# A decoder layer in float32 on one core: the product with the values moved ahead of the next pair's scores, its sums in the projections' bank, the output projection moved last

### What does this kernel compute?

```python
# attention with 256 keys and 77 grid keys, 16 heads of 64, 32 batches of 256 queries
k_new = concat([keys @ Wk.T + bk, key_grid @ Wgk.T + bgk], axis=1)     # 256 + 77 = 333 keys
v_new = concat([keys @ Wv.T + bv, key_grid @ Wgv.T + bgv], axis=1)
q = queries @ Wq.T + bq
att = einsum('bhqd,bhdk->bhqk', q, k_new) * scale
att = softmax(masked(att), axis=-1)
out = einsum('bhqk,bhkd->bhqd', att, v_new)
x = layernorm(x + out.reshape(b, nq, 1024) @ Wo.T + bo)
# before it: x = layernorm(x + linear_attention(x)); after it: a router, 8 experts, layernorm
```

### Which lines change?

In the attention stage weighted_values(j-1) comes ahead of scores(j) on PE, and writes its sums to the second half of the projections' bank (proj) rather than to score[0]. So it needs keys(j+1) to have been copied, and queries(j+1), which writes the same bank, waits until ACT and DVE have read the sums (o_ready). round_output and output_rest stand at the head of a step on ACT and DVE. On PE, transposes 2 and 3 follow each other, and the output projection comes last.

In the grid stage a tile of values has both its 512-column halves in one PSUM tensor of two banks, is taken by one addition on DVE and by one store, with 2 buffers instead of 4 half ones. In the places left out only counts and indices follow.

```diff
@@ -175,7 +176,7 @@
...
         gk_ps = [ctx.enter_context(nc.psum_tensor(f"gk_ps{i}", [P, 512], F32)) for i in range(OUTS)]
-        gv_ps = [ctx.enter_context(nc.psum_tensor(f"gv_ps{i}", [P, 512], F32)) for i in range(OUTS)]
+        gv_ps = [ctx.enter_context(nc.psum_tensor(f"gv_ps{i}", [P, XF], F32)) for i in range(VOUTS)]
         staged = [sem(f"staged{i}") for i in range(STAGES)]
...
@@ -265,10 +265,13 @@
...
 
-            def values(n, g, t, rows, i):
-                wait(pe, gv_ready, n - OUTS + 1)
-                products(gv_ps[n % OUTS][0:rows, :], part(ctx_t[g % 2], slice(t, t + rows)),
-                         part(wgv, slice(i * 512, i * 512 + 512))).then_inc(gv_full, 1)
+            def values(n, g, t, rows):
+                wait(pe, gv_ready, n - VOUTS + 1)
+                wait(pe, weights.gv_stored[n % VOUTS], 16 * (n // VOUTS))
+                for i in range(2):
+                    cols = slice(i * 512, i * 512 + 512)
+                    mm = products(gv_ps[n % VOUTS][0:rows, cols], part(ctx_t[g % 2], slice(t, t + rows)), part(wgv, cols))
+                mm.then_inc(gv_full, 1)
 
...
@@ -280,9 +283,9 @@
...
                         pe.wait_ge(stage_split, first)
-                    if done < len(tiles) and tiles[done][0] == g:
-                        _, t, rows, _, i = tiles[done]
-                        values(done, g, t, rows, i)
+                    if j % 2 == 1 and done < len(tiles) and tiles[done][0] == g:
+                        _, t, rows, _ = tiles[done]
+                        values(done, g, t, rows)
                         done += 1
...
@@ -348,12 +351,11 @@
...
             dve.wait_ge(biases_ready, 2)
-            for n, (g, t, rows, token, i) in enumerate(value_tiles()):
+            for n, (g, t, rows, token) in enumerate(value_tiles()):
                 dve.wait_ge(gv_full, n + 1)
-                wait(dve, weights.gv_stored[n % OUTS], 16 * (n // OUTS))
-                dve.tensor_tensor(weights.gv_out[0:rows, n % OUTS, :], gv_ps[n % OUTS][0:rows, :],
-                                  gv_bias[0:rows, i * 512:i * 512 + 512], ALU.add).then_inc(gv_ready, 1)
-                piece = piece_after(n)
+                dve.tensor_tensor(weights.gv_out[0:rows, n % VOUTS, :], gv_ps[n % VOUTS][0:rows, :], gv_bias[0:rows, :],
+                                  ALU.add).then_inc(gv_ready, 1)
+                piece = piece_after(n, 2)
                 if piece is not None:
...
@@ -690,7 +693,6 @@
...
                 wait(pe, masked_ready, STEPS * p + 4 * j)
-                wait(pe, o_ready, PAIRS * p + j - 1)
                 pe.wait_ge(k_ready, PAIRS * p + j + 1)
...
@@ -706,6 +708,7 @@
...
             def queries(b, j):
+                wait(pe, o_ready, PAIRS * b + j - 1)
                 pe.wait_ge(k_ready, PAIRS * b + j + 1)
...
@@ -734,11 +737,12 @@
...
                 pe.wait_ge(prob_t_ready, STEPS * b + 4 * j + 4)
+                pe.wait_ge(k_ready, min(PAIRS * b + j + 3, PAIRS * B) if isinstance(b, int) else PAIRS * b + j + 3)
                 for k in range(3):
...
                         h = 2 * j + i
-                        mm = pe.matmul(score[0][half(i), 0:S], v_s[0:rows, k, h * DK:h * DK + DK],
+                        mm = pe.matmul(proj[half(i), S:2 * S], v_s[0:rows, k, h * DK:h * DK + DK],
                                        prob_t[0:rows, i, k, :], start=(k == 0), stop=(k == 2))
...
@@ -829,6 +833,10 @@
...
                 for j in range(PAIRS):
+                    if j == 0 and route:
+                        weighted_values(p - 1, PAIRS - 1)
+                    if j > 0 and attend:
+                        weighted_values(p, j - 1)
                     if attend:
...
@@ -836,14 +844,6 @@
...
                         queries(p + 1, 0)
-                    if attend:
-                        pe.wait_ge(masked_ready, STEPS * p + 4 * j + 1)
-                    if j == 0 and route:
-                        if not attend:
-                            pe.wait_ge(o_ready, PAIRS * p - 1)
-                        weighted_values(p - 1, PAIRS - 1)
-                    if j > 0 and attend:
-                        weighted_values(p, j - 1)
                     others(p, j)
...
@@ -854,12 +854,11 @@
...
                         transposes(p, j, 2)
+                        transposes(p, j, 3)
                     if j == 0 and route:
...
                         output(p, j - 1)
-                    if attend:
-                        transposes(p, j, 3)
 
...
@@ -902,7 +901,7 @@
...
                 act.wait_ge(out_full, PAIRS * b + j + 1)
-                act.activation(o_t[0][:, :], score[0][:, 0:S], ACT.Copy).then_inc(o_rounded, 1)
+                act.activation(o_t[0][:, :], proj[:, S:2 * S], ACT.Copy).then_inc(o_rounded, 1)
 
...
@@ -942,6 +941,10 @@
...
                 for j in range(PAIRS):
+                    if j == 0 and route:
+                        round_output(p - 1, PAIRS - 1)
+                    if j > 0 and attend:
+                        round_output(p, j - 1)
                     if attend:
...
@@ -952,10 +955,6 @@
...
                         exponential(p, j, 3)
-                    if j == 0 and route:
-                        round_output(p - 1, PAIRS - 1)
-                    if j > 0 and attend:
-                        round_output(p, j - 1)
                     others(p, j)
...
@@ -1015,7 +1014,7 @@
...
                 dve.wait_ge(o_rounded, PAIRS * b + j + 1)
-                dve.tensor_tensor(o_t[1][:, :], score[0][:, 0:S], plain(o_t[0][:, :]), ALU.subtract
+                dve.tensor_tensor(o_t[1][:, :], proj[:, S:2 * S], plain(o_t[0][:, :]), ALU.subtract
                                   ).then_inc(o_ready, 1)
...
@@ -1143,6 +1142,10 @@
...
                 for j in range(PAIRS):
+                    if j == 0 and route:
+                        output_rest(p - 1, PAIRS - 1)
+                    if j > 0 and attend:
+                        output_rest(p, j - 1)
                     if attend:
...
@@ -1169,10 +1172,6 @@
...
                         weigh(p, j, 3)
-                    if j == 0 and route:
-                        output_rest(p - 1, PAIRS - 1)
-                    if j > 0 and attend:
-                        output_rest(p, j - 1)
                     if front:
...
```

More of the change, by code:

```diff
@@ L52 @@
 OUTS = 4
+VOUTS = 2
 GROUP = 6 * G
@@ L132, in split, with sems @@
                 return sb(name + "_hi", shape, F32R), sb(name + "_lo", shape, F32R)
-            def sems(name):
-                return [w.enter_context(nc.semaphore(f"{name}{i}")) for i in range(OUTS)]
+            def sems(name, n):
+                return [w.enter_context(nc.semaphore(f"{name}{i}")) for i in range(n)]
             weights = Weights(
@@ L141, in decoder_kernel @@
                 row_bias=sb("row_bias", [P, 4, C]), gk_out=sb("gk_out", [P, OUTS, GROUP]),
-                gv_out=sb("gv_out", [P, OUTS, 512]), gk_stored=sems("gk_stored"), gv_stored=sems("gv_stored"))
+                gv_out=sb("gv_out", [P, VOUTS, XF]), gk_stored=sems("gk_stored", OUTS), gv_stored=sems("gv_stored", VOUTS))
             prepare(nc, io, consts, weights, gk_dram, gv_dram)
@@ L199, in value_tiles, with piece_after @@
         def value_tiles():
[L201 to L206, removed]
+            return [(g, t, rows, c0 + t) for g, (c0, size) in enumerate(GROUPS) for t, rows in token_tiles(size)]
+        def piece_after(n, every):
+            return first + n // every if n % every == every - 1 and first + n // every < len(stages) else None
         @block.sync
@@ L243, in _ @@
                 sp.wait_ge(gv_ready, n + 1)
-                sp.dma_start(gv_dram[token:token + rows, i * 512:i * 512 + 512],
-                             weights.gv_out[0:rows, n % OUTS, :]).then_inc(weights.gv_stored[n % OUTS], 16)
-                piece = piece_after(n)
+                sp.dma_start(gv_dram[token:token + rows, :], weights.gv_out[0:rows, n % VOUTS, :]
+                             ).then_inc(weights.gv_stored[n % VOUTS], 16)
+                piece = piece_after(n, 2)
                 if piece is not None and piece + STAGES < len(stages):
@@ L328, in _ @@
                     store(n - 1)
-                piece = piece_after(n)
+                piece = piece_after(n, 4)
                 if piece is not None:
@@ L373, in _ @@
                     pool.wait_ge(gk_full, PAIRS * (g - 1))
-                    pool.wait_ge(gv_full, PAIRS * (g - 1))
+                    pool.wait_ge(gv_full, PAIRS // 2 * (g - 1))
                 stand(pool, p_stood)
@@ L618, in _ @@
                 sp.wait_ge(weights.gk_stored[i], 16 * len(range(i, n_gk, OUTS)))
-                sp.wait_ge(weights.gv_stored[i], 16 * len(range(i, n_gv, OUTS)))
+            for i in range(VOUTS):
+                sp.wait_ge(weights.gv_stored[i], 16 * len(range(i, n_gv, VOUTS)))
             load_x(0)
@@ L1332, in grid_tiles @@
 def grid_tiles():
```

(2 more changed lines are left out.)

### Where does the old version spend its time?

One profiled execution on the slowest core, in us unless ns is written; L12 is line 12 of the kernel. 1 busy time (PEld: TensorE's weight loads), 2 busy tenths in 40 slices (PEclk: granted clock), 3 DMA queues, 4 the chain that ended last, 5 costly groups with the idle time before them and its releaser, 6 DMA issues. The chain is left out here.

```text
span 2813.1 us, 65728 instructions
## 1 busy us (share of the span) xinstructions
PE 2561.1 (91%) x17680; PEld 2013.3 (72%) x17680; DVE 1731.2 (62%) x6432; ACT 1696.9 (60%) x4624; POOL 1419.2 (50%) x1429
## 2 busy tenths in 40 slices
PE   7979999999999999999999999999999999959920
PEld 6867777777777777777777777777777777649920
DVE  3446666666666666666666666666666666535556
ACT  3336666666666666666666666666666666636623
POOL 1135555555555555555555555555555555510057
PEclk9989999999999999999999999999999999979965
DMA  8531111111111111111111111111111111033146
GB/s 260 195 106 44 43 43 40 43 43 42 42 41 42 38 43 42 42 40 38 41 40 40 41 40 40 39 39 40 39 40 37 33 36 38 19 153 136 67 148 218
DMA packets 135835, 179.52 MB, mean 64 GB/s; under 512 B 56452, under 2 KB 79375, under 8 KB 133469
## 3 DMA queue, kind: packets, MB, share of 16 engines
q1 hardware_dynamic: 122588, 155.30, 18.3%
q0 software_dynamic: 6144, 12.37, 1.5%
q10 hardware_dynamic: 6912, 10.10, 1.0%
HBM read 128.38 MB, written 53.74 MB: 65 GB/s over the span
## 5 line engine op out<-in xcount | busy, mean ns | idle before, releaser
L1238 POOL TENSOR_SCALAR prob<-prob,inv_total 128x333 f32<-128x333 f32 x512 | 586.2, 1145 | 846.6 <-DVE inv_total L1008 846.5
L1002 DVE CUSTOM_DVE_ANT_0 masked<-score,mask_add 128x333 f32<-128x333 f32 x1024 | 479.4, 502 | 622.7 <-PE score L705 467.5
L892 ACT ACTIVATE prob<-masked,low 128x333 f32<-128x333 f32 x1024 | 576.9, 566 | 327.0 <-DVE low L1002 326.6
L899 ACT ACTIVATE prob_t<-prt 128x384 f32<-128x384 f32 x1024 | 475.9, 494 | 287.7 <-PE prt L728 286.0
L728 PE MATMUL prt<-consts,prob 128*128 128x128 f32 x3072 | 467.7, 275 | 20.3 <-POOL prob L1238 19.9
L741 PE MATMUL score<-prob_t,v_s 128*64 128x256 f32 (+1 forms) x3072 | 388.6, 388 | 34.1 <-DVE low L1002 33.4
L728 PEld LDWEIGHTS prt<-consts,prob 128*128 128x128 f32 x3072 | 353.8, 141 | 51.7 <-POOL prob L1238 30.4
L705 PE MATMUL score<-k_s,q_s 64*128 64x333 f32 x2048 | 360.3, 468 | 0.0
L741 PEld LDWEIGHTS score<-prob_t,v_s 128*64 128x64 f32 (+1 forms) x3072 | 198.8, 136 | 144.2 <-issue 39.6
L1212 POOL TENSOR_SCALAR mask_add<-mask_in 128x1024 bf16<-128x1024 uint8 x256 | 272.6, 1065 | 21.6
L1013 DVE TENSOR_SCALAR prob<-prob,inv_total 128x333 f32<-128x333 f32 x512 | 258.6, 505 | 18.2
(11 more groups left out here) (197 smaller groups left out, 5756.7 us busy)
## 6 DMA issues: line engine op xcount, KB each, us to landing
mask_in<-in_mask SPq DMA_DIRECT2D x128, 256.0 KB, 2.7
v_s<-gv_dram SPq DMA_DIRECT2D x64, 154.0 KB
k_s<-gk_dram SPq DMA_DIRECT2D x256, 38.5 KB, 1.8
gk_dram<-gk_out ACTq DMA_DIRECT2D x40, 231.0 KB, 3.1
gv_dram<-gv_out SPq DMA_DIRECT2D x32, 256.0 KB, 3.7
x_t_in<-in_x_t SPq DMA_DIRECT2D x32, 256.0 KB, 2.7
f_t_in<-in_f_t SPq DMA_DIRECT2D x32, 256.0 KB, 3.9
x_in<-in_x SPq DMA_DIRECT2D x32, 256.0 KB, 3.8
```

The lines of the kernel that those rows point to most:

```text
L892: act.activation(prob[:, m, 0:NK], masked[:, m, :], ACT.Exp, bias=low[:, c:c + 1], scale=-1.0, accum_out=total[:, c:c + 1]).then_inc(prob_ ...
L899: act.activation(prob_t[:, i, :, t * P:t * P + P], prt[m % 2][:, 0:PW].rearrange("p (k q) -> p k q", k=3), ACT.Copy).then_inc(prob_t_ready, 1)
L1002: dve.tensor_tensor_reduce(masked[:, m, :], score[m][:, 0:NK], mask_add[:, c % (4 * RING), :], -SCALE, 3e38, ALU.add, ALU.min, low[:, c:c ...
L1238: pool.tensor_scalar(prob[:, m, 0:NK], prob[:, m, 0:NK], inv_total[:, c:c + 1], None, ALU.mult).then_inc(pool_weighted, 1)
```

### What were the times without the change?

| | |
|---|---|
| time before, median of 3 runs | 2815.47 us (2813.52 to 2815.55) |
| profiled execution, its own time | 2815.32 us |
| its span | 2813.1 us |
| PE busy | 2561.1 us (91%) |
| PE weight loads busy | 2013.3 us (72%) |
| DVE, ACT, POOL busy | 1731.2 (62%), 1696.9 (60%), 1419.2 us (50%) |
| PE busy from 1000 to 2000 us | 972.12 us |
| PE busy from 50 to 100 us (grid stage) | 50.00 us |
| PE waits from 900 to 1629 us, ten periods: L741 for DVE low | 11.8 us, 10 times, longest 1.4 |
| the same: L728 for POOL prob | 6.3 us, 10 times, longest 0.7 |
| the same: o_proj for DVE o_t_lo | 2.2 us, 10 times, longest 0.2 |

### What did the forecast say?

TensorE was taken to hardly wait in the attention stage, so new waits add to the time: 1.2 + 0.7 + 0.4 + 1.4 = 3.7 us a period, taken as 2.8, times 31 periods, 87 us; 2900 us, range 2835 to 2950.

### Did it help?

Change in run time: +2.9%.

The change made the kernel 2.9% slower: 2895.79 us (median of 4 runs, 2895.66 to 2898.03) against 2814.49 us for the kernel before beside it. The ratio is 1.0291, 95% interval 1.0273 to 1.0309.

The account below looks back on a forecast made before the run.

Parts of the forecast that it names:

- The product with the values waits for the last copy, 0.2 us a pair, 1.6 in all.: Attention stage: only one output projection, 0.8 us, covers the last tile's copy; about 0.2 us lost in each of 8 pairs.
- Pair 3 loses 0.7 us, pair 6 0.4.: Attention stage: mask, exponential and weighting take 4.0 us, pair 3's PE work covers 3.3; pair 6, awaiting a norm, estimated 0.4.
- The stretch from pair 7 to pair 0 does not shorten, and its waits grow by 1.4.: Period's end: VectorE's work sets pair 0's transposes; one product less leaves about 1.4 us more waiting, including two 0.2 us waits.
- The change removes the wait of 1.2 us ahead of the product with the values.: Attention stage, pair 0: PE's wait of 11.8 us in ten periods, 1.2 us each, goes with the new order.
- The grid stage stays even.: Grid stage: its matmuls stay the same and run through, so its time does not change.
- Some will overlap, so 2.8 instead of 3.7.: Attention loop: added waits sum to at most 3.7 us a period; 2.8 taken for overlap, times 31 periods, 87 us.
- my undiscounted sum: Attention loop: 1.2 + 0.7 + 0.4 + 1.4 = 3.7 us a period at most, before allowing for overlap.
- The sign: Whole kernel: slower, chance 0.85, against faster 0.10 and within 0.2% 0.05.

### Why the forecast met the time, and where its steps did not

The measured outcome, 81 us slower, comes of two effects of opposite sign that meet in the same kernel. The new order of the attention stage costs far more than 81 us, and the change's edit in the grid stage gives a part back by moving VectorE's loop to another place in its program.

| | time | a period of the loop |
|---|---|---|
| before | 2814.49 us | 71.88 us |
| grid stage's part alone | 2748.01 us (ratio 0.9756) | 69.42 us |
| the same, with 62 semaphore increments that nothing waits for, ahead of VectorE's loop | 2813.94 us (ratio 1.0002) | 71.79 us |
| attention stage's part alone | 2997.05 us (ratio 1.0655) | 77.6 us |
| the whole change | 2895.79 us (ratio 1.0291) | 73.93 us |

(Each ratio is to runs of the kernel before made beside it, whose medians are 2814.13 to 2817.33 us.)

The loop of the attention stage has 310 instructions in VectorE's program, at numbers 581 to 891 in the kernel before. There, each jump back is followed by gaps on VectorE, and the first mask of pair 0 starts 2.8 us after the start of its scores instead of 1.0; the instruction queue carries 167 packets. The grid stage's part shortens the program ahead of the loop by 62 instructions. With the loop at 519 to 829 the gaps are gone and the packets are 26. Putting 62 semaphore increments in the place of those instructions brought gaps, packets and time back.

With the loop in its new place, the new order costs 2895.79 - 2748.01 = 148 us; in its old place, 2997.05 - 2814.13 = 183 us. Likewise the place is worth 69 us in the old order and 2997.05 - 2895.79 = 101 us in the new one, so the two parts alone, +183 and -69 us, do not add up to the 81 us of both. It fits this that in the new order PE has one product less to do while VectorE stands in its gaps; no run shows it by itself. The new order is the main cause of the loss, and the mechanism was forecast: the product with the values, 1.45 us of PE work, no longer stands between the scores and the transposes, and the chain of mask, exponential and weighting is laid bare. The start-to-start times of the scores show it pair by pair (the kernel with the grid part alone, in which PE shows no wait in ten periods of the loop, and the kernel after):

| pair | 0 | 1 | 2 | 3 | 4 | 5 | 6 | 7 |
|---|---|---|---|---|---|---|---|---|
| grid part alone, us | 8.01 | 9.44 | 9.12 | 7.67 | 8.98 | 9.18 | 8.56 | 8.45 |
| whole change, us | 8.40 | 10.12 | 10.13 | 8.42 | 9.38 | 9.06 | 9.04 | 9.37 |

The sum is 4.5 us a period. The clearest case is the last full period, behind the loop, where some pairs have no other work for PE. There the first transposes of three pairs wait 1.75 to 1.76 us each, and 0.29 to 0.30 us before. The timeline of PE in the kernel before, last full period:

```profile
2409.02 0.84 PE L728 MATMUL prt<-consts,prob 128*128 128x128 f32 x6 [0.29 <-POOL prob L1238]
...
2417.68 0.85 PE L728 MATMUL prt<-consts,prob 128*128 128x128 f32 x6 [0.30 <-POOL prob L1238]
```

and in the kernel after:

```profile
2483.35 0.84 PE L731 MATMUL prt<-consts,prob 128*128 128x128 f32 x6 [1.75 <-POOL prob L1237]
...
2493.07 0.85 PE L731 MATMUL prt<-consts,prob 128*128 128x128 f32 x6 [1.76 <-POOL prob L1237]
```

The difference, 1.46 us, is the size of the product that went away.

Now the steps of the forecast (2.8 us a period, 87 us, 2900 us):

- "The product with the values waits for the last copy, 0.2 us a pair, 1.6 in all." Held in kind. From the start of the output projection to the product, PE takes 0.90 to 1.10 us where the projection alone took 0.80; over the eight pairs this is 1.2 us. That it would be 0.67 us in every pair without the projection as cover was shown by putting the projection back between transposes 2 and 3: 3021.78 us, in one run.
- "Pair 3 loses 0.7 us, pair 6 0.4." Held: PE waits 0.68 us for the weighted tile in pair 3, and pairs 3 and 6 take 0.75 and 0.48 us more.
- "The stretch from pair 7 to pair 0 does not shorten, and its waits grow by 1.4." Against the kernel before this failed: the two pairs took 8.45 + 10.11 = 18.6 us in the mean and take 9.37 + 8.40 = 17.8 after. I took VectorE's late start of pair 0 for work on VectorE. It was the gap of 3.6 us behind the loop's jump back, of which VectorE stands only 1.85 us, for PE's scores, once the grid part is in. Against the kernel with the grid part alone the two pairs grew by 1.3 us, which is the size I had worked out.
- "The change removes the wait of 1.2 us ahead of the product with the values." It went, but not by the new order. The grid part alone removed it, with the old order untouched; with the attention part alone late masks held PE in pair 0 at other products, 1.4 us at a product of the values' projection and 0.5 us at the queries, and pair 0 took 11.1 us in the mean.
- "The grid stage stays even." This is the step that failed outright. The stage itself did stay even when its part stood alone (first scores at 180.29 us against 180.05), but its part took 69 us off the attention stage, a term that the forecast put at nothing.
- Missed: transpose 3, that of the fourth tile, waits 0.66 us in pair 1 for ScalarE's copy to free its bank and 1.17 us in pair 2 for VectorE's weighting, and the rank product, a small product of the router in pair 7, waits 0.80 us for a mask. From scores to scores these three pairs take 0.7, 1.0 and 0.9 us more than with the grid part alone. The wait in pair 2 is on the path: moving the router's normalisation behind the weighting took the kernel after from 2895.79 to 2857.44 us. It needs the early product too, since the output projection put last alone, with transpose 3 as early, left the time at 2813.87 us against 2817.33.
- "Some will overlap, so 2.8 instead of 3.7." Little did. The order costs 4.5 us a period without the gap, and that is more than my undiscounted sum.

So it is luck that the total came out within 5 us: the order's cost, forecast at 87 us, was 148, and this error of about 60 us was offset by a gain of 69 us that I had not seen. The sign was not luck: the new order alone makes the kernel slower, by the mechanism forecast. The rows that would have told were there: 167 packets on the instruction queue, and VectorE idle at the head of every pass of the loop for "issue", which is the profile's word for time in which it sees the engine wait for nothing.

What stays open: the early product was run only together with its new bank and with the new heads of the steps on ScalarE and VectorE, so their shares are read from the traces and not shown by runs. The queries follow the scores without a wait for the bank in the steady periods of the kernel after, which speaks against a large share for it. Nor are the loop's place and the length of VectorE's program parted, since both changed together in every run. In the kernel before, pair 0 takes 8.0 us in the last two periods ahead of the loop's first jump back and 9.8 to 10.3 us in the 28 behind it, in one and the same program, which speaks for the place.

### What carries over to other kernels?

A product that PE does while other engines work on its last result is cover, and moving it away is paid wherever the rest of PE's work in that step is shorter than their chain; list the cover of each step, the one with the least work first. Before crediting a wait at a loop's boundary to the engine's work, look at what the waiting instruction waited for: "issue" together with packets on the instruction queue was here a matter of where the loop stands in that engine's program, and an edit ahead of the loop, in another stage, took it away. The wait can also be put down to another engine: 3.23 us stood under ScalarE's name with the attention part alone, and ScalarE had been done for the last 0.8 of them. When a change has parts in different stages, run each alone, and both together: here they were worth +183 and -69 us alone and +81 together.

### What did the runs show of the hardware that was not expected?

62 instructions more or less ahead of a loop in VectorE's program moved the kernel by 2.4% (2748.01 and 2813.94 us). With the loop's 310 instructions at numbers 581 to 891, each pass behind a jump back had a gap at its start, 3.6 us in the old order, and a second near 1.5 us shortly after; each pass had a third of 0.4 us in pair 3; and the execution had 166 or 167 packets on the instruction queue. With them at 519 to 829 the first mask of pair 0 came 1.0 us after the start of its scores instead of 2.8, the other two gaps were gone, and the packets were 26. The packets were so in all four kernels at the first place and in all four at the second. In the page's figures the 141 extra packets carry 1.15 MB, about 40 KB for each of the loop's 29 passes.

The Trainium skill, in "Runtime: NRT & Kernel Launch", section "Instruction fetch mechanics", states that an engine's instruction memory is filled block by block, and that a taken branch to a target outside the blocks it holds makes the engine wait for a fetch. The gap at the loop's branch and the packets of this case agree with that. Which of the loop's blocks were dropped, and at which places the loop would fit, no run here shows.
